# Transposes into one 16-bit PSUM bank per tile, the row of scales through DRAM, and more copies on VectorE

### Which function is being tuned?

```
xn = layernorm(x)                              # over the 1024 features
s  = recurrence(xn) @ output_w.T               # 64 states, scan over tokens
g  = silu(gelu(xn @ tern(W1).T + b1) @ tern(W2).T + b2)
x1 = x + s * g
xn = layernorm(x1)
q  = round(xn * 127 / absmax_row) ; rho = absmax_row / 127   # one scale per token
dt = clip(softplus(q @ tern(W_dt).T * scale_dt * rho), 0.001, 1)
b_t, c_t = clip(q @ tern(W_x).T * scale_x * rho, -5, 5)
y  = selective_scan(dt, b_t) * tanh(c_t)       # over tokens
out = x1 + y * silu(xn @ tern(weight).T * scale_f)
```

### Which lines change?

All transposes become 16-bit transposes into one bank per tile (`tb`). In the second layer norm each tile has a bank of its own (4 to 7) that is kept from statistics to normalization, so `tr_norm` is gone, and so is the wait in `tr_stat` for the statistics of an earlier tile; the quantized tile goes through bank 3. In the first layer norm VectorE makes all copies. In the second VectorE copies the quantized tiles, ScalarE those of xn. The row of scales is written to DRAM by four small DMAs per group and read back, broadcast to 128 partitions, by one; GpSimd issues them, and only VectorE waits for the row.

```diff
+        def tb(b):
+            return ps[:, 512 * b:512 * (b + 1)].bitcast(BF16)
+        def tb3(b):
+            return tb(b).rearrange("p (c t) -> p c t", t=128)
@@ TensorE, first layer norm
-                if t >= 2:
-                    if t % 2 == 0:
-                        e.wait_ge(s_ev, t // 2)
-                    else:
-                        e.wait_ge(s_eva, t // 2)
+                if t >= 4:
+                    e.wait_ge(s_ev, t - 3)
...
-                    m = e.matmul(ps[:, 512 * b + 128 * c:512 * b + 128 * (c + 1)], xtok[t % 2][:, c * 128:(c + 1) * 128], identb[:],
-                                 start=True, stop=True)
+                    m = e.transpose(tb(4 + t % 4)[:, 128 * c:128 * (c + 1)], xtok[t % 2][:, c * 128:(c + 1) * 128], identb[:])
@@ TensorE, second layer norm
             def tr_stat(g, tt):
-                b = 4 + 2 * (tt % 2)
-                if tt >= 2:
-                    e.wait_ge(s_bn2, 4 * g + tt - 1)
...
-            def tr_norm(g, tt):
-                if tt:
-                    e.wait_ge(s_n2, 4 * g + tt)
-                else:
-                    e.wait_ge(s_bn2, 4 * g + 4)
-                for c in range(DC):
-                    m = e.matmul(ps[:, 2048 + 128 * c:2048 + 128 * (c + 1)], X[g][:, c, tt * 128:(tt + 1) * 128], identb[:],
-                                 start=True, stop=True)
-                m.then_inc(s_t1, 1)
...
                     e.wait_ge(s_e3, 4 * g + tt)
                 src = qt if q else xn1t
                 e.wait_ge(s_q2 if q else s_n2, 4 * g + tt + 1)
+                if tt == 0 and not q:
+                    e.wait_ge(s_bn2, 4 * g + 4)
                 for c in range(DC):
-                    m = e.matmul(ps[:, 3072 + 128 * c:3072 + 128 * (c + 1)], src[:, c * 128:(c + 1) * 128], identb[:],
-                                 start=True, stop=True)
+                    m = e.transpose(tb(3 if q else 4 + tt)[:, 128 * c:128 * (c + 1)], src[:, c * 128:(c + 1) * 128], identb[:])
                 m.then_inc(s_t3 if q else s_t2, 1)
-                if q:
-                    e.matmul(ps[:, 1536 + 128 * tt:1536 + 128 * (tt + 1)], onesf[:], diag[:], start=True, stop=True)._wait_ge(
-                        s_dg, 4 * g + tt + 1).then_inc(s_rho, 1)
...
                 e.wait_ge(s_e3, 4 * g)
-                e.wait_ge(s_rrow, g)
@@ VectorE
                 if q >= 2:
                     evac(2 * q - 4)
+                    evac(2 * q - 3)
...
-                e.wait_ge(s_rrow, g + 1)
+                e.wait_ge(s_rrow, 16 * (g + 1))
...
+            def back_q(g, tt):
+                if tt == 0 and g == 0:
+                    e.wait_ge(s_spill, 16)
+                e.tensor_copy(X[QS[g]][:, :, tt * 128:(tt + 1) * 128], tb3(3))._wait_ge(s_t3, 4 * g + tt + 1).then_inc(s_e3, 1)
...
+                if p >= 15 and (p - 15) % 4 == 0 and (p - 15) // 4 < TT:
+                    back_q(g, (p - 15) // 4)
@@ ScalarE
-            def rho_out(g):
-                if g == 0:
-                    e.wait_ge(s_absa, 8)
-                e.activation(rrow[:], bank(3), Act.Copy)._wait_ge(s_rho, 4 * g + 4).then_inc(s_rrow, 1)
+            def back_x(g, tt):
+                e.activation(X[g][:, :, tt * 128:(tt + 1) * 128], tb3(4 + tt), Act.Copy)._wait_ge(s_t2, 4 * g + tt + 1).then_inc(s_e2, 1)
@@ GpSimd
+            def rho(g):
+                for tt in range(TT):
+                    e.dma_start(out=rhod[g, tt * 128:(tt + 1) * 128].rearrange("(p one) -> p one", one=1),
+                                in_=amx[:, 4 * tt + 2:4 * tt + 3])._wait_ge(s_am3, 4 * g + tt + 1).then_inc(s_rhow, 16)
+                if g == 0:
+                    e.wait_ge(s_absa, 8)
+                e.wait_ge(s_rhow, 64 * (g + 1))
+                e.dma_start(out=rrow[:], in_=rhod[g:g + 1, :].broadcast_to([128, GW])).then_inc(s_rrow, 16)
...
             for g in range(1, G + 1):
+                rho(g - 1)
```

More of the change, by code:

```diff
@@ L63, in build_core @@
     c_oned = I("c_oned", [128, N], BF16)
+    rhod = nc.dram_tensor("rhorows", [G, GW], F32, kind="Internal").ap()
     xnsp = nc.dram_tensor("xnspill", [128, DC, GW], BF16, kind="Internal").ap()
@@ L129, in build_core @@
         amx = at("amx", o + 2752, [128, 16], F32)
-        diag = at("diag", HOLE, [128, 128], F32)
         car = at("carry", HOLE + 512, [128, 24], F32)
@@ L150, in bank @@
             return ps[:, 512 * b:512 * (b + 1)]
-        def pair(b):
-            return ps[:, 512 * b:512 * (b + 2)]
+        def tb(b):
+            return ps[:, 512 * b:512 * (b + 1)].bitcast(BF16)
+        def tb3(b):
+            return tb(b).rearrange("p (c t) -> p c t", t=128)
         def sem(name):
@@ L166, in build_core @@
         s_bn, s_rs, s_nm, s_xt = sem("ln1_stat"), sem("ln1_rstd"), sem("ln1_nmr"), sem("ln1_norm")
-        s_tp, s_ev, s_eva = sem("ln1_tr"), sem("ln1_evac_dve"), sem("ln1_evac_act")
+        s_tp, s_ev = sem("ln1_tr"), sem("ln1_evac")
         s_mtp, s_mtd, s_xs, s_sq, s_kvm = sem("mix_half_pool"), sem("mix_half_dve"), sem("mix_made"), sem("mix_sq"), sem("kv_mm")
@@ L175, in build_core @@
         s_t1s, s_bn2, s_rs2, s_nm2 = sem("ln2_tr_stat"), sem("ln2_stat"), sem("ln2_rstd"), sem("ln2_nmr")
-        s_t1, s_n1, s_n2, s_amx = sem("ln2_tr"), sem("ln2_norm"), sem("ln2_norm_bf"), sem("ln2_amax")
-        s_q1, s_q2, s_dg, s_rho = sem("q_round"), sem("q_bf"), sem("rho_diag"), sem("rho_mm")
+        s_n1, s_n2, s_amx = sem("ln2_norm"), sem("ln2_norm_bf"), sem("ln2_amax")
+        s_q1, s_q2, s_am3, s_rhow = sem("q_round"), sem("q_bf"), sem("rho_made"), sem("rho_spilled")
         s_t2, s_t3, s_e2, s_e3, s_rrow = sem("xn1_tr"), sem("q_tr"), sem("xn1_evac"), sem("q_evac"), sem("rho_row")
@@ L303, in _ @@
             for t in range(16):
-                if t >= 2:
-                    if t % 2 == 0:
-                        e.wait_ge(s_ev, t // 2)
-                    else:
-                        e.wait_ge(s_eva, t // 2)
+                if t >= 4:
+                    e.wait_ge(s_ev, t - 3)
                 e.wait_ge(s_xt, t + 1)
-                b = 4 + 2 * (t % 2)
                 for c in range(DC):
-                    m = e.matmul(ps[:, 512 * b + 128 * c:512 * b + 128 * (c + 1)], xtok[t % 2][:, c * 128:(c + 1) * 128], identb[:],
-                                 start=True, stop=True)
+                    m = e.transpose(tb(4 + t % 4)[:, 128 * c:128 * (c + 1)], xtok[t % 2][:, c * 128:(c + 1) * 128], identb[:])
                 m.then_inc(s_tp, 1)
@@ L334, in _ @@
                 elif a == 1:
-                    e.wait_ge(s_ev, 8)
-                    e.wait_ge(s_eva, 8)
+                    e.wait_ge(s_ev, 16)
                 else:
@@ L407, in tr_stat @@
                 for c in range(DC):
-                    m = e.matmul(ps[:, 512 * b + 128 * c:512 * b + 128 * (c + 1)], X[g][:, c, tt * 128:(tt + 1) * 128], identb[:],
-                                 start=True, stop=True)
+                    m = e.transpose(tb(4 + tt)[:, 128 * c:128 * (c + 1)], X[g][:, c, tt * 128:(tt + 1) * 128], identb[:])
                 m.then_inc(s_t1s, 1)
-            def tr_norm(g, tt):
-                if tt:
-                    e.wait_ge(s_n2, 4 * g + tt)
-                else:
-                    e.wait_ge(s_bn2, 4 * g + 4)
-                for c in range(DC):
-                    m = e.matmul(ps[:, 2048 + 128 * c:2048 + 128 * (c + 1)], X[g][:, c, tt * 128:(tt + 1) * 128], identb[:],
-                                 start=True, stop=True)
-                m.then_inc(s_t1, 1)
             def tr_back(g, tt, q):
@@ L439, in ln2_at @@
                     tr_stat(g, p - 4)
-                if p >= 10 and (p - 10) % 4 == 0 and (p - 10) // 4 < TT:
-                    tr_norm(g, (p - 10) // 4)
                 if p >= 13 and (p - 13) % 4 == 0 and (p - 13) // 4 < TT:
@@ L479, in _ @@
                 if g == 1:
-                    e.wait_ge(s_n2, 4)
+                    e.wait_ge(s_e2, 4)
                     scale(4, scl[:, 2:5], 2)
@@ L495, in _ @@
             e.wait_ge(s_e3, 4 * G)
-            e.wait_ge(s_rrow, G)
             for c in range(DC):
@@ L507, in evac @@
             def evac(t):
-                b = 4 + 2 * (t % 2)
                 g, tt = t // TT, t % TT
-                e.tensor_copy(X[g][:, :, tt * 128:(tt + 1) * 128], pair(b).rearrange("p (c t) -> p c t", t=128))._wait_ge(
+                e.tensor_copy(X[g][:, :, tt * 128:(tt + 1) * 128], tb3(4 + t % 4))._wait_ge(
                     s_tp, t + 1).then_inc(s_ev, 1)
@@ L566, in _ @@
             evac(12)
+            evac(13)
             setup_b()
             evac(14)
+            evac(15)
             def mix_a(n):
@@ L716, in stat2 @@
             def stat2(g, tt):
-                b = 4 + 2 * (tt % 2)
-                e.bn_stats(bst[:, 12 * tt:12 * tt + 6], bank(b))._wait_ge(s_t1s, 4 * g + tt + 1)
-                n = dv(e.bn_stats(bst[:, 12 * tt + 6:12 * tt + 12], bank(b + 1)))
```

(22 more changed lines are left out.)

### What does the profiler show before the change?

One profiled execution on the slowest core, in us unless ns is written; L12 is line 12 of the kernel. 1 busy time (PEld: TensorE's weight loads), 2 busy tenths in 40 slices (PEclk: granted clock), 3 DMA queues, 4 the chain that ended last, 5 costly groups with the idle time before them and its releaser, 6 DMA issues.

```text
span 1048.0 us, 11892 instructions; the slowest of 8 cores (1039.7 to 1048.0 us)
## 1 busy us (share of the span) xinstructions
PE 825.9 (79%) x3974; PEld 385.8 (37%) x3974; DVE 678.3 (65%) x1142; ACT 652.4 (62%) x829; POOL 95.0 (9%) x118
## 2 busy tenths in 40 slices
PE   2375669899688588877899999989999998358670
PEld 1342224443244233333354444435444443333220
DVE  5758659734665376776742388893327889529994
ACT  5778869856488566556477545556844565455661
POOL 0034300100100000010100001110000111000000
PEclk9999789999899798988899999989999999559985
DMA  8993169596675254555510022232000232100211
GB/s 242 347 346 106 61 208 336 176 318 229 209 234 188 101 133 138 135 133 128 106 32 1 1 31 34 58 63 59 1 1 11 51 61 54 37 1 11 30 21 20
DMA packets 31611, 116.61 MB, mean 111 GB/s; under 512 B 4352, under 2 KB 4608, under 8 KB 30272
## 3 DMA queue, kind: packets, MB, share of 16 engines
q1 hardware_dynamic: 21536, 88.58, 26.2%
q0 software_dynamic: 10016, 27.27, 13.7%
HBM read 98.01 MB, written 17.83 MB: 111 GB/s over the span
## 4 chain that ended last, share of the span: by engine, by line
PE 48%; issue 21%; ACT 12%; DVE 9%; DMA 5%; SPq 2%; POOL 1%; DVEq 0%; ACTq 0%; POOLq 0%
PE ps L397 15%; PE ps L361 15%; PE ps L371 9%; PE ps L459 5%; DMA w1f<-w1p 2%; ACT hq L896 2%; DMA stage<-l1p 2%; DVE l1q L639 2%; ACT absdump L825 1%; SPq L251 1%; ACT x1n L956 1%; DMA stage<-w2p 1%; ACT xslot L964 1%; DVE sgate L659 1%; POOL outT L1058 1%
## 5 line engine op out<-in xcount | busy, mean ns | idle before, releaser
L397 PE MATMUL ps<-xslot,l1q 128*128 128x512 bf16 x1024 | 248.7, 406 | 58.6 <-DVE l1q L639 34.1
L361 PE MATMUL ps<-xslot,w1q 128*128 128x512 bf16 x1024 | 245.2, 396 | 15.1 <-DVE w1q L634 7.7
L397 PEld LDWEIGHTS ps<-xslot,l1q 128*128 128x128 fp8e4 x1024 | 103.3, 103 | 198.3 <-issue 96.9
L371 PE MATMUL ps<-hq,w2q 128*128 128x512 bf16 x768 | 169.7, 380 | 0.0
L361 PEld LDWEIGHTS ps<-xslot,w1q 128*128 128x128 fp8e4 x1024 | 100.4, 101 | 137.8 <-issue 43.8
L896 ACT ACTIVATE hq<-ps,vp 128x512 bf16<-128x512 f32 x128 | 87.5, 693 | 74.4 <-PE ps L361 74.2
L371 PEld LDWEIGHTS ps<-hq,w2q 128*128 128x128 fp8e4 x768 | 75.1, 98 | 90.7
L1017 ACT ACTIVATE l_al<-l_al 128x512 f32<-128x512 f32 x32 | 20.2, 630 | 123.2 <-DVE l_al L680 123.2
L643 DVE TENSOR_REDUCE absc<-stage 128x1 f32<-128x1024 f32 x56 | 67.4, 1210 | 33.1 <-DMA stage<-l1p 24.7
L890 ACT ACTIVATE stage<-stage,scl 128x1024 int32<-128x1024 f32 x64 | 71.1, 1141 | 26.1 <-DMA stage<-w2p 15.6
L1058 POOL DMA_DIRECT2D outT<-l_c x32 | 28.2, 881 | 614.7 <-DVE l_c L714 614.7
(11 more groups left out here) (169 smaller groups left out, 1228.0 us busy)
## 6 DMA issues: line engine op xcount, KB each, us to landing
stage<-l1p SPq DMA_DIRECT2D x61, 512.0 KB, 4.5
stage<-w2p SPq DMA_DIRECT2D x58, 512.0 KB, 6.6
w1f<-w1p SPq DMA_DIRECT2D x8, 2048.0 KB, 40.3
outT<-l_c POOLq DMA_DIRECT2D x33, 256.0 KB, 4.8
xtile<-x SPq DMA_DIRECT2D x16, 512.0 KB, 15.4
xring<-xT POOLq DMA_DIRECT2D x27, 256.0 KB, 3.7
outT<-xring POOLq DMA_DIRECT2D x27, 256.0 KB, 3.5
xnspill<-xslot POOLq DMA_DIRECT2D x1, 1024.0 KB, 6.1
```

The lines of the kernel that those rows point to most:

```text
L361: m = e.matmul(bank(b), w1q[p][:, c * 128:(c + 1) * 128], X[g][:, c, :], start=(c == 0), stop=(c == DC - 1))
L371: m = e.matmul(bank(b), w2q[j][:, c * 128:(c + 1) * 128], hq[j][:], start=(j == 0), stop=(j == J - 1))
L397: m = e.matmul(bank(w), l1q[4 * c + w][:, d * 128:(d + 1) * 128], src[:, d, :], start=(d == 0), stop=(d == DC - 1))
```

### What were the times without the change?

| stretch of the profiled execution (us from start) | length | PE busy | VectorE busy | ScalarE busy | clock |
|---|---|---|---|---|---|
| 0 to 65: first layer norm | 65.00 | 25.43 | 38.97 | 44.72 | 1.00 |
| 258 to 347: ffn1 of group 1, norm of group 0, weight sums | 89.00 | 71.31 | 53.27 | 60.79 | 0.92 |
| 512 to 584: ffn1 of group 2, norm of group 1 | 72.00 | 67.11 | 24.40 | 49.50 | 0.95 |
| 700 to 772: ffn1 of group 3, norm of group 2 | 72.00 | 67.24 | 24.02 | 49.21 | 0.95 |
| 888 to 958: norm of group 3, start of its layer 1 | 70.00 | 39.07 | 38.96 | 36.01 | 0.63 |

### What did the forecast say?

VectorE and ScalarE, not TensorE, were taken to set the pace where the change acts. Savings of 4 (last norm) + 9 (middle stages) + 5 (group 1) + 1 (first layer norm) = 19 us gave 1034 us, range 1024 to 1045.

### Faster or slower?

The edit cost 3.3% of the run time.

The changed kernel takes 1088.55 us (median of 5 runs; 1053.19 us before). The ratio is 1.0327, 95% interval 1.0293 to 1.0362: 3.3% slower, where 1034 us was forecast. One of the five runs (1109.15 us) was in a slower state of the chip, in which the cores of a die are granted a lower clock, and the ratios here leave such runs out. The profiled execution took 1089.25 us; its slowest core is core 7 with a span of 1087.6 us, while the quickest core needs 1056.3 us. Before, the cores lay between 1039.7 and 1048.0 us.

A forecast was written before the change was run, and what follows sets the result against it.

The forecast's parts named there:

- some 3.5 us beyond the norm to arrive: Last group: the row through DRAM has the time of the last matmuls' first block, some 3.5 us beyond the norm.
- The way to lose that the prediction named: Row's tiny writes queue behind 512 KB loads, holding each group's first evictions 5 us; VectorE's copies delay maxima: 1058 us, 0.06 slower.
- The two middle stages: Middle feed-forward stages hide part of the chain but lose transposes, row matmuls and some stall: 4.5 us saved each.
- The last norm: Last norm stretch: three shorter periods save 3 us; with the 0.59 us row copy gone before the first matmul, 4 us.
- A period of 6.4 us per tile: Last norm stretch: tile period falls from 7.43 to 6.4 us, not to the 4.4 us of ScalarE's work alone.
- Group 1 without the row: First feed-forward stage: TensorE waited 6.0 us for statistics; with a bank per tile it runs three blocks ahead: 5 us saved.
- The first layer norm: First layer norm: gives 1 us, its last transposes behind a long setup matmul and VectorE making both last copies.
- The sum of the rest: Whole kernel: gains of 4 + 9 + 5 + 1 = 19 us.

### Why was the prediction wrong?

The main cause of the 3.3% loss is one DMA pattern: 128 scales, one from each partition, written as four-byte elements side by side into 512 bytes of DRAM. Such a write took 6.8 to 9.8 us to land (medians of two cores of the changed kernel) and 15.1 us at the end of the slowest core, and behind such writes the loads hardly moved (15 GB/s from 303 to 313 us on the slowest core). Sixteen of them per core, added to the kernel before and read by nobody, made it slower from 1053.91 to 1098.53 us (ratio 1.0392); the same sixteen with the elements 512 bytes apart landed in 1.7 us and cost nothing (1056.28 us against 1055.06, ratio 1.0004). With the row made on the chip again and everything else of the change kept, the kernel took 1029.59 us (ratio 0.9769).

- **The step that failed: the row would have "some 3.5 us beyond the norm to arrive", and otherwise cost nothing.** It was given no term in the sum. On the slowest core the last write took 15.1 us, the read back 4.3 us, and VectorE sat idle for 15.2 us before its first eviction. The last group took 49.4 us from the first transpose of its norm to that eviction, and 39.1 us with the row made on the chip.
- **The way to lose that the prediction named had the order of the queue turned round.** It let tiny writes queue behind the large loads and delay the evictions by 5 us, for 1058 us in all. In truth the writes held up the loads: in the feed-forward stage of group 1, where the 512 KB loads of layer 1's weights are on the path, VectorE's waits for them rose from 24.7 to 76.8 us, with the DMA engines at 132 GB/s instead of 204, and the stage from 97.6 to 143.2 us. With the row on the chip it took 89.3 us. So 53.9 us of the loss lie here, and 1058 us was 30 us short.
- **The two middle stages (feed-forward of groups 2 and 3) were sized low.** 4.5 us each were forecast, 6.2 and 6.7 us measured (63.9 and 63.8 us for 70.2 and 70.5). Little is loaded there (47 and 33 GB/s), and the slow writes finish behind the remaining feed-forward blocks. With the row on the chip they gained 4.6 and 3.9 us.
- **The last norm was near in size, in part by luck.** 4 us were forecast; with the row on the chip 4.5 us were measured to the first layer 1 matmul (35.5 for 40.0 us). A period of 6.4 us per tile was forecast for 7.43 us, and 6.07 us was measured. But three such periods were counted, and only two of the three are that long before the change; the first is 5.1 us in both kernels. The two save 2.7 us, and 1.7 us come behind the last tile, where only the 0.59 us of the row's copy was counted, a copy that this kernel still makes.
- **Group 1 without the row was sized low.** 5 us were forecast, 8.3 us measured (89.3 for 97.6 us).
- **The first layer norm was sized low.** 1 us was forecast; the mixing after it starts at 61.8 us with the row on the chip, 65.2 us before. VectorE's copy there was priced at 1.17 us and takes 0.67 us in 16 bits; no run shows how much of the 3.4 us that makes.
- **The sum of the rest was low.** 19 us of gain were forecast without a cost for the row; with the row on the chip the kernel gains 24.3 us (1029.59 for 1053.91), and the four kinds of stages above add up to 24.7 us. The direction was missed by the one term that was not priced.

Why neighbouring bytes are slow stays open. The same write took 15.1 us at the end of one core and 6.85 us at the end of another in the same execution, so there is no fixed time for an element. The Trainium skill, page DMA: Bandwidth & Descriptors, section Specifications, says that below 512 bytes the DMA does a read-modify-write. By that rule, 128 read-modify-writes of one stretch of DRAM could have to take turns, and the runs fit it. But the rule by size alone would make the spread writes slow as well, and they landed in 1.7 us; there the measurement decides. No run shows a read-modify-write itself, and none tells how far apart the elements must be, between 4 and 512 bytes. The two forms were also measured on different chips, each against the kernel before on its own.

The cores share the damage. In the changed kernel core 0's DMA engines were 91% busy at 72 GB/s (203 GB/s before) from 296 to 300 us, when it had written no row yet and cores 1 and 2 had. So a core's loads wait for other cores' writes too, as far as one profile and clocks that count from each core's own start can tell. How fast a core would be that writes alone was not tried. The spans of the cores after the change lie 31.3 us apart, before 8.3 us.

### What carries over to other kernels?

- Price every DMA by the shape of its runs at the target, not by its bytes: a column of 128 four-byte elements gathered into a contiguous row of DRAM took 6.8 to 15.1 us in the cases timed here and slowed the loads beside it, and by the trace those of other cores too. Where such a row is needed, make it on the chip (diagonal and matmul with ones cost 0.29 us of VectorE and 0.69 us of TensorE per tile here, and the copy 0.60 us of ScalarE per group); spreading the elements makes the write harmless, though what the read back would then cost was not tried.
- A cost can land far from where it is added. The row was needed at the end of a stage, but its writes hurt where weight loads were on the path. Ask of each new DMA which loads share the engines with it.
- A bundle of changes is best split before it is judged: the transposes in 16 bits and the kept tiles bring 2.3%, and the row through DRAM hid it (1029.59 us without it, 1088.55 us with it).

### What did the runs show of the hardware?

- Neighbouring four-byte writes to DRAM: 128 of them take 6.8 to 13.6 us (medians of cores) and up to 18.6 us (core 2 of the changed kernel), against medians of 1.7 us when they lie 512 bytes apart, 1.8 us for 128 runs of 512 bytes, and 1.6 us for four-byte elements into 128 partitions of SBUF.
- They hold more than their own queue: the loads that they delay are issued by SyncE, the writes by GpSimd. During group 1 the DMA engines were 82% busy while moving 132 GB/s. A core's loads slow down even before its own first write, once other cores write (core 0: 72 GB/s at 91% busy).
- A VectorE copy of 128x1024 out of PSUM takes 0.69 us from 16-bit to 16-bit and 1.17 us from 32-bit to 16-bit. The Trainium skill, page VectorE: DVE Perf Modes, section Why PSUM operands drop a tier, puts operands in PSUM at up to twice the rate in 16 bits and at the single rate in fp32; by that rule, the trace agrees in direction, with a factor of 1.7. ScalarE gains nothing: its copy takes 1.00 to 1.02 us from either kind.
